# Routing and expert products of three layers in one block, with units computed before the weights are known

## What was changed

In layers 0, 2 and 3 `route` and `run_experts` become one block, `routed_experts`. Casts and logits come first; then TensorE issues the gate and up products of the first K units (10, 12 and 13) between the steps of the routing. For these and the next four units ScalarE also copies U out of PSUM, GpSimd multiplies silu and up, and VectorE applies the weights; from then on the work is divided as before. From unit K on each unit is followed by two down products until they have caught up. The rings for silu and h are longer, layer 2 has five weight buffers in place of three, GpSimd makes some of the low parts of the weights, and `keep_clock` issues fewer products.

```diff
-                keep_clock(nc, g, inv[2], 6, P)
+                keep_clock(nc, g, inv[2], 3, P)
...
-                keep_clock(nc, g, turn_idle, 24, P)
+                keep_clock(nc, g, turn_idle, 17, P)
...
-def run_experts(nc, g, name, x, gates, experts, hidden, W, gate_index, base=None, resident=None):
...
-    HB, SB, LEAD, WB, GB = 4, 4, 2, 3, 4
+    E, NH, NT = experts, hidden // P, N // P
+    FIRST, SECOND, K = early
+    COPIED = K + 4
+    SB, HB, LEAD, WB, GB = K + 4, 10, 2, W.buffers if W else 0, 3 if capacity is not None else 4
...
-        t = ph.sb("t", [P, NBLK, TB])
+        sg, uu, h = ph.sb("sg", [P, SB, TB]), ph.sb("uu", [P, COPIED, TB]), ph.sb("h", [P, HB, TB])
...
+                sp.wait_ge(s["gates_out"], 2)
+                sp.dma_start(gates_out, gT[:, :]).then_inc(s["gates_stored"], 16)
+                sp.wait_ge(s["gates_stored"], 16)
                 for e in range(E):
                     k = e % GB
                     if e >= GB:
-                        sp.wait_ge(s["gated"], U * (e - GB + 1))
-                    sp.dma_start(gate[:, k, :], gates[e:e + 1, :].partition_broadcast(P).rearrange("p o n -> p (o n)")).then_inc(gate_loaded[k], 16)
+                        sp.wait_ge(s["h_ready"], U * (e - GB + 1))
...
-                    if n >= 2:
+                    if 2 <= n < COPIED + 2:
+                        pe.wait_ge(s["u_copied"], n - 1)
+                    elif n >= 2:
                         pe.wait_ge(s["h_ready"], n - 1)
...
-                for n in range(TOTAL + LEAD):
-                    if n < TOTAL:
-                        gate_up(n)
-                    if n >= LEAD:
-                        down(n - LEAD)
+                for t in range(NT):
+                    last = nc.tensor.matmul(logits[:, t * E:(t + 1) * E], x[:, t * P:(t + 1) * P], w, start=True, stop=True)
+                last.then_inc(s["scored"], 1)
+                for n in range(FIRST):
+                    gate_up(n)
+                if capacity is not None:
+                    pe.wait_ge(slots_ready, 1)
+                    nc.tensor.matmul(totals, g.ones[:, :], flat(slots), start=True, stop=True).then_inc(ranked, 1)
+                    nc.tensor.matmul(ranks, g.part("tri"), flat(slots), start=True, stop=True).then_inc(ranked, 1)
+                for n in range(FIRST, SECOND):
+                    gate_up(n)
+                pe.wait_ge(s["shifted"], 2)
+                for t in range(NT):
+                    last = nc.tensor.transpose(Y[0:E, t // 4, (t % 4) * P:(t % 4 + 1) * P], ex[:, t, :], g.ident[:, :])
+                    if t == 7:
+                        last.then_inc(s["turned"], 1)
+                last.then_inc(s["turned"], 1)
+                for n in range(SECOND, K):
+                    gate_up(n)
+                downs = 0
+                for n in range(K, TOTAL):
+                    gate_up(n)
+                    for _ in range(2):
+                        if downs <= n - LEAD:
+                            down(downs)
+                            downs += 1
+                for n in range(downs, TOTAL):
+                    down(n)

...
+                def copy_gates():
+                    act.wait_ge(s["turned"], 1)
+                    nc.scalar.activation(gT[:, 0:2 * BANK].rearrange("e (x n) -> e x n", n=BANK), Y[0:E, 0:2, :], ACT.Copy).then_inc(s["gates_out"], 1)
                 weights_high(0)
                 for b in range(NBLK):
                     nc.scalar.activation(xh[:, block(b)], x[:, block(b)], ACT.Copy).then_inc(s["x_high"], 1)
+                act.wait_ge(s["shifted"], 1)
+                nc.scalar.activation(ex[:, :, :], ex[:, :, :], ACT.Exp).then_inc(s["exp_done"], 1)
                 for n in range(TOTAL):
+                    if n == SECOND:
+                        copy_gates()
                     act.wait_ge(s["g_full"], n + 1)
                     if n >= SB:
                         act.wait_ge(s["h_ready"], n - SB + 1)
                     nc.scalar.activation(sg[:, n % SB, :], G[n % 2][:, 0:TB], ACT.Silu).then_inc(s["silu_done"], 1)
+                    if n < COPIED:
+                        act.wait_ge(s["u_full"], n + 1)
+                        nc.scalar.activation(uu[:, n, :], UP[n % 2][:, 0:TB], ACT.Copy).then_inc(s["u_copied"], 1)
                     if n % U == 0 and n // U + 1 < E:
                         weights_high(n // U + 1)

             @blk.gpsimd
             def _(pool):
-                for n in range(TOTAL):
+                def weights_low(e):
+                    pool.wait_ge(s["w_high"], e + 1)
+                    nc.gpsimd.tensor_tensor(wl[:, e % 2, :], pair_of(e), wh[:, e % 2, :].bitcast(F32), ALU.subtract).then_inc(s["w_low"], 1)
+                split = 0
+                for e in range(1, (K + 1) // U + 1):
+                    weights_low(e)
+                    split = e
+                pool.wait_ge(s["shifted"], 2)
+                for n in range(COPIED):
+                    pool.wait_ge(s["silu_done"], n + 1)
+                    pool.wait_ge(s["u_copied"], n + 1)
+                    part = sg[:, n % SB, :]
+                    nc.gpsimd.tensor_tensor(part, part, uu[:, n, :], ALU.mult).then_inc(s["joined"], 1)
+                for n in range(COPIED, TOTAL):
                     e, b = n // U, n % U // NH
-                    if n % U == 0:
+                    if n % U == 0 or n == COPIED:
                         pool.wait_ge(gate_loaded[e % GB], 16 * (e // GB + 1))
                     pool.wait_ge(s["silu_done"], n + 1)
                     part = sg[:, n % SB, :]
...
+                dve.wait_ge(s["scored"], 1)
+                src = logits[:, 0:NT * E].rearrange("p (t e) -> p t e", e=E)
+                if bias is None:
+                    ordered(V.tensor_copy(L[:, :, :], src))
+                else:
+                    ordered(V.tensor_tensor(L[:, :, :], src, bias.unsqueeze(1).to_broadcast([P, NT, E]), ALU.add))
+                largest()
...
+                V.tensor_tensor(ex[:, :, :], ex[:, :, :], wide(r[:, :].unsqueeze(2)), ALU.mult).then_inc(s["shifted"], 1)
+                dve.wait_ge(s["turned"], 2)
+                V.tensor_copy(gT[:, 2 * BANK:3 * BANK], Y[0:E, 2, :])
+                V.tensor_copy(gT[:, 3 * BANK:N], Y[0:E, 3, 0:N - 3 * BANK]).then_inc(s["gates_out"], 1)
+                split = (K + 1) // U
                 for n in range(TOTAL):
-                    dve.wait_ge(s["gated"], n + 1)
-                    dve.wait_ge(s["u_full"], n + 1)
+                    e, b = n // U, n % U // NH
+                    value = sg[:, n % SB, :]
+                    if n < COPIED:
+                        if n % U == 0:
+                            dve.wait_ge(gate_loaded[e % GB], 16 * (e // GB + 1))
+                        dve.wait_ge(s["joined"], n + 1)
+                        factor = gate[:, e % GB, block(b)]
+                    else:
+                        dve.wait_ge(s["gated"], n - COPIED + 1)
+                        dve.wait_ge(s["u_full"], n + 1)
+                        factor = UP[n % 2][:, 0:TB]
                     if n >= HB:
                         dve.wait_ge(s["h_used"], n - HB + 1)
-                    nc.vector.tensor_tensor(h[:, n % HB, :], sg[:, n % SB, :], UP[n % 2][:, 0:TB], ALU.mult).then_inc(s["h_ready"], 1)
-                    if n % U == 0 and n // U + 1 < E:
+                    V.tensor_tensor(h[:, n % HB, :], value, factor, ALU.mult).then_inc(s["h_ready"], 1)
+                    if n % U == 0 and split < n // U + 1 < E:
                         weights_low(n // U + 1)
...
-        route(nc, g, "f0r", g.HT, g.part("f0_w"), g.part("f0_b"), 8, 2, g.gates[0:8, :])
-        run_experts(nc, g, "f0", g.HT, g.gates, 8, 256, W, 4)
+        routed_experts(nc, g, "f0", g.HT, g.part("f0_w"), g.part("f0_b"), 8, 2, g.gates[0:8, :], 256, W, 4, (0, 4, 10))
...
-        W = ExpertWeights(ph, 32, P, 3, sources)
+        W = ExpertWeights(ph, 32, P, 5, sources)
...
-        route(nc, g, "f2r", g.HT, g.part("f2_w"), g.part("f2_b"), 32, 4, g.gates[0:32, :], carry=carry[:, :])
-        run_experts(nc, g, "f2", g.HT, g.gates, 32, P, W, 6, base=h0)
+        routed_experts(nc, g, "f2", g.HT, g.part("f2_w"), g.part("f2_b"), 32, 4, g.gates[0:32, :], P, W, 6, (0, 7, 12), base=h0, carry=carry[:, :])
...
-        route(nc, g, "f3r", g.HT, g.part("f3_w"), None, E, 2, g.gates[0:E, :], capacity=int(1.25 * N / E))
-        run_experts(nc, g, "f3", g.HT, g.gates, E, H, None, 7, resident=(lambda which, e, c: WT[:, e, which, c, :], lambda e: WT[:, e, 0:2, :, :].rearrange("p m c d -> p (m c d)")))
+        routed_experts(nc, g, "f3", g.HT, g.part("f3_w"), None, E, 2, g.gates[0:E, :], H, None, 7, (6, 9, 13), capacity=int(1.25 * N / E), resident=(lambda which, e, c: WT[:, e, which, c, :], lambda e: WT[:, e, 0:2, :, :].rearrange("p m c d -> p (m c d)")))
```

(128 more changed lines are left out.)

## The computation

```python
logits = jnp.einsum('bsh,he->bse', x, Wr) + br
routing_weights, expert_indices = jax.lax.top_k(logits, TOP_K)
routing_weights = jax.nn.softmax(routing_weights, axis=-1)
c = jnp.sum(jax.nn.one_hot(expert_indices, E, dtype=x.dtype) * routing_weights[..., None], axis=-2)
gate = jnp.einsum('bsh,ehi->besi', x, W1)
up = jnp.einsum('bsh,ehi->besi', x, W3)
h = jax.nn.silu(gate) * up
y = jnp.einsum('besi,eih->besh', h, W2)
out = jnp.einsum('bse,besh->bsh', c, y)
```

## Where the time went without the edit

| | |
|---|---|
| median of 3 executions | 2066.21 us (2065.88 to 2076.31) |
| profiled execution, its span | 2066.11 us, 2064.3 us |
| PE, DVE, ACT, POOL busy | 91%, 54%, 35%, 44% |
| layer 0: first logit product, first expert product | 183.5 us, 201.6 us |
| layer 2: the same | 1289.9 us, 1311.7 us |
| layer 3: the same | 1900.9 us, 1926.2 us |
| 220 to 360 us (experts of layer 0): PE busy, granted clock | 130.0 of 140 us, 0.97 |
| 184 to 206 us (its routing and first units): the same | 15.8 of 22 us, 0.80 |
| first products of layer 0 (202.5 to 206.6 us), later ones: distance | 0.37 us, 0.20 us |
| layer 0: ACT silu of 448 columns, POOL product with the weights | 0.55 us, 1.15 us |

### One profiled run, no edit

One profiled execution on the slowest core, in us unless ns is written; L12 is line 12 of the kernel. 1 busy time (PEld: TensorE's weight loads), 2 busy tenths in 40 slices (PEclk: granted clock), 3 DMA queues, 4 the chain that ended last, 5 costly groups with the idle time before them and its releaser, 6 DMA issues. The chain is left out here.

```text
span 2064.3 us, 30456 instructions
## 1 busy us (share of the span) xinstructions
PE 1881.3 (91%) x11378; PEld 1392.5 (67%) x11378; DVE 1106.0 (54%) x1929; ACT 730.1 (35%) x1492; POOL 902.3 (44%) x875
## 2 busy tenths in 40 slices
PE   4997998899789999979898988899998999999798
PEld 2777775888677777754546556677775666667676
DVE  2443332599437888857688584433333444434433
ACT  2443332688424444324304023233332322232332
POOL 0000662577205777633354441355552555442364
PEclk9998999999769999989999999899998999999899
DMA  8882211000010121100000000343432222211210
GB/s 322 340 356 68 98 42 42 1 0 0 7 29 36 67 66 35 34 19 1 35 0 2 0 1 17 120 151 134 148 134 106 90 90 90 67 54 62 95 50 18
DMA packets 49967, 156.28 MB, mean 76 GB/s; under 512 B 4423, under 2 KB 27060, under 8 KB 49188
## 3 DMA queue, kind: packets, MB, share of 16 engines
q1 hardware_dynamic: 49828, 154.44, 20.3%
HBM read 153.10 MB, written 1.32 MB: 75 GB/s over the span
## 5 line engine op out<-in xcount | busy, mean ns | idle before, releaser
L1967 POOL TENSOR_TENSOR f_sg<-f_sg,f_gate 128x448 f32<-128x448 f32 x256 | 300.5, 1174 | 368.6 <-ACT f_sg L1955 246.8
L1984 DVE TENSOR_TENSOR f_h<-f_sg,f_U 128x448 f32<-128x448 f32 x256 | 159.2, 622 | 326.6 <-POOL f_sg L1967 326.6
L1955 ACT ACTIVATE f_sg<-f_G 128x448 f32<-128x448 f32 x256 | 139.7, 546 | 342.3 <-PE f_G L1896 342.2
L2723 POOL TENSOR_SCALAR x_v<-x_v 125x512 f32<-125x512 f32 x96 | 139.9, 1486 | 143.8 <-DVE x_v L2870 143.8
L1894 PE MATMUL f_G<-f_xh,f_wh 128*128 128x448 f32 x256 | 181.3, 708 | 18.9 <-DVE f_xl L1978 18.9
L2111 ACT ACTIVATE f_sg<-f_zc,f1w_vec 128x448 f32<-128x448 f32 x128 | 85.9, 671 | 140.7 <-DVE f_zc L2126 140.3
L2870 DVE TENSOR_TENSOR x_v<-x_kv,x_bvb 125x512 f32<-125x512 f32 x96 | 66.4, 692 | 110.6 <-PE x_kv L2760 110.6
L2839 ACT ACTIVATE x_kT<-x_kv,pack 128x500 f32<-128x500 f32 x96 | 65.0, 677 | 159.9 <-PE x_kv L2749 158.2
L2078 PE MATMUL f_Y<-f_h,f1w_raw 128*128 128x448 f32 x256 | 117.3, 541 | 0.1
L1930 PE MATMUL f_Y<-f_h,f2h_raw 128*128 128x448 f32 x256 | 116.7, 538 | 0.4 <-DVE f_h L1984 0.4
L2126 DVE TENSOR_SCALAR f_zc<-f_G,f_low,f_high 128x448 f32<-128x448 f32 x128 | 94.6, 740 | 37.3 <-PE f_G L2033 35.7
(11 more groups left out here) (451 smaller groups left out, 4365.1 us busy)
## 6 DMA issues: line engine op xcount, KB each, us to landing
f_gate<-gates SPq DMA_DIRECT2D x56, 896.0 KB, 5.0
x_ctxT<-in_ctxT_dram SPq DMA_DIRECT2D x32, 1500.0 KB, 10.7
x_ctx<-in_ctx_rows_dram SPq DMA_DIRECT2D x16, 1536.0 KB, 9.8
f1w_raw<-in_L_ffn_W_dram SPq DMA_DIRECT2D x16, 256.0 KB, 2.9
f2h_raw<-in_L_ffn_W_up_dram SPq DMA_DIRECT2D x64, 64.0 KB, 1.9
f0w_raw<-in_L_ffn_W_dram SPq DMA_DIRECT2D x24, 128.0 KB, 2.2
f3w_WT<-in_f_weights_dram SPq DMA_DIRECT2D x2, 1536.0 KB, 7.8
x1f_cT<-in_cT_x1f_dram SPq DMA_DIRECT2D x1, 2048.0 KB, 8.1
```

Of the source, the lines that this page charges most:

```text
L1955: nc.scalar.activation(sg[:, n % SB, :], G[n % 2][:, 0:TB], ACT.Silu).then_inc(s["silu_done"], 1)
L1967: nc.gpsimd.tensor_tensor(part, part, gate[:, e % GB, block(b)], ALU.mult).then_inc(s["gated"], 1)
L1984: nc.vector.tensor_tensor(h[:, n % HB, :], sg[:, n % SB, :], UP[n % 2][:, 0:TB], ALU.mult).then_inc(s["h_ready"], 1)
L2723: nc.gpsimd.tensor_scalar(vm, vm, 0.0, None, ALU.max).then_inc(s["vals_ready"], 1)
```

## A guess before measuring

TensorE was taken to set the pace of the expert products, idle for them during routing. 38 + 7 - 3 = 42 us for three layers, plus 5 us for shorter clock products, gave 47 us: 2020 us, range 2006 to 2036.

## On the chip

Run time went down by 1.4%.

| | before | with the change |
|---|---|---|
| median | 2068.68 us (4 runs, 2065.88 to 2076.31) | 2040.65 us (4 runs, 2037.91 to 2043.60) |
| profiled execution, its span | 2066.11 us, 2064.3 us | 2042.71 us, 2040.9 us |

The ratio is 0.9862, with a 95% interval of 0.9843 to 0.9881: 28 us faster. The forecast was 2020 us with a range up to 2036 us, so the direction was right and the size was not.

What follows compares the result with a forecast made beforehand.

Steps and rivals of the forecast that it cites:

- The main cause of the gain: Layers 0, 2, 3: units 0 to K-1 (10, 12, 13) run their six products during the routing; net 38 us.
- The way of counting: Units of products done by the first h: two in the old kernel, K+1 in the new, in layers 0, 2, 3.
- The step that failed: Each net early unit in layers 0, 2 and 3 (9, 11 and 12) saves 1.2 us, 38 us together.
- The forecast of 13.2 us in layer 2 and 14.4 us in layer 3: Net gain by the first h in these layers: 11 and 12 units of 1.2 us.
- the term of 38 us: Net 9, 11 and 12 units of 1.2 us gained by the first h in the three layers.
- the way to lose: GpSimd's products and VectorE's routing slow each other; 256 units take 2.2 us each, 60 us back, about 2080 us; slower 0.02.
- 7 us for products no longer at the 1.2 GHz level: First units of each layer: products no longer 0.37 instead of 0.20 us apart, 2.4 us per layer, 7 us in all.
- 3 us of idle time and late transposes: Loss over three layers: TensorE idle 1 us each before the first down product; transposes 1 to 3 us later, casts about offsetting.
- 7 - 3: Three layers: 7 us gained from products leaving the 1.2 GHz level, less 3 us of TensorE idle time.
- The 5 us for shorter filler products: Ten normalisations and the second layer's routing: shorter clock products let inverse products start earlier, 5 us less some lost clock.

## Afterwards

### Why the prediction had the direction right and the size wrong

**The main cause of the gain was named rightly: units computed while the routing weights are made and travel.** The kernel fell from 2068.7 to 2040.7 us. With the early units taken out and the merged block kept, it took 2064.1 us, and the kernel before 2069.9 us in the runs taken beside it. Its three blocks summed to 599.6 us, those of the change to 572.5 us, those of before to 600.7 us. So the early units are worth 23 us in the medians and 27 us in the blocks.

**The way of counting held.** The forecast counted up to the first h, which needs the weights in any order, and took eleven, thirteen and fourteen units of products by then, a net of 9, 11 and 12 units of 1.2 us, 38 us. The traces show 10.7, 13.0 and 14.0 units by the first h, and 1.7, 1.8 and 1.7 before. In layer 0 the stretch from the first h to the start of the last down product fell from 124.9 to 114.0 us, by 10.9 us, where 9 units are worth 10.8 us.

**The step that failed: in layers 2 and 3 those units were not worth their 1.2 us, since VectorE, slowed by GpSimd, could not carry them away.** From the first h to the start of the last down product, in us:

| layer | before | change | change without the early product of silu and up |
|---|---|---|---|
| 0 | 124.9 | 114.0 | 113.3 |
| 2 | 250.4 | 246.9 | 236.3 |
| 3 | 124.5 | 113.7 | 109.7 |

The forecast of 13.2 us in layer 2 and 14.4 us in layer 3 came true only without that product (14.1 and 14.8 us); with it they gave 3.5 and 10.8 us. So the term of 38 us measured 25 us. A product of two SBUF tiles on VectorE took 1.54 us while GpSimd multiplied SBUF tiles too, and 0.62 us when GpSimd was quiet, in the kernel without GpSimd's product and in the change itself as soon as GpSimd's run had ended. GpSimd's own rose from 1.15 us ahead of the first h of layer 2 to 1.51 us beside VectorE's. In layer 2 the cast for unit 16 stood behind thirteen h of 1.45 us in VectorE's queue, and TensorE stood 5.81 us. In the first 25 us from the first h of layer 2 TensorE was busy 17.5 us at a granted clock of 0.80 in the change, and 24.2 us at 1.00 without the product: the waits cost a second time, since the products behind them were 0.37 us apart. Without the product the three blocks were 14.7 us shorter.

The forecast did name this slowing as the way to lose, but spread it thinly over 256 units and priced it at 60 us, and left it out of its sum. It acts on the 47 early units alone, since all others multiply by a tile in PSUM and keep 0.62 us.

The Trainium skill, "SBUF — State Buffer", section "Who interferes with whom", says that a VectorE instruction with two SBUF inputs contends with a GpSimd instruction that reads SBUF, while one with at most one SBUF input, outside the modes that use both port pairs, does not. This case's trace agrees: 1.54 us against 0.62 us by the operands and by GpSimd's state, and no slowing of the PSUM form. The section "SBUF: two separate sides" of the same page of the Trainium skill has the shared ports as a lock that one side holds for a whole instruction. Alone, GpSimd's products started 1.11 us apart and VectorE's 0.54 us apart, 1.65 us for one after the other; side by side in layer 2 a pair took 1.47 us. So the trace is near this rule, but does not bear out a lock over the full length of both.

Removing the last wait showed how far it was a symptom. With the cast for expert 4 moved ahead, TensorE waited 3.85 us for the h of unit 16 instead, and the kernel took 2041.5 us. GpSimd had started its product for that unit 5.4 us before VectorE came to the h. So in layer 2 it was VectorE's queue of slow h that held TensorE, and not the place of the sixteen products in GpSimd's queue. How much of the 14.7 us would come back with all of the arithmetic and no slowing stays open. With the product made on VectorE the early h took about 0.6 us, but the kernel took 2044.7 us, held by a GpSimd cast of 4.67 us and by the order of the products.

**A term that was counted twice.** The forecast added 7 us for products no longer at the 1.2 GHz level. In the kernel before, 38 of the first expert products of the three layers followed 0.37 us behind the last one, 28 of them ahead of the first h, and a count of the units done by the first h already holds these. Nor did the level go away: the change still has 22 such distances (7, 7 and 8). In layer 0 the 28 logit products took 5.03 us instead of 3.26 us as well, though 3.27 and 3.29 us in two other kernels with the same code up to there. The forecast's next term, 3 us of idle time and late transposes, was of the same kind. What the two of them stood for, the way from the end of the normalisation to the first h, came out at 4 us less in the three layers together (22.5, 26.9 and 29.7 us before; 22.0, 25.3 and 27.9 us after). That this equals 7 - 3 is luck: without early units the way took 19.8, 24.6 and 28.0 us, so the merged block shortened it by 6.7 us and the early units gave 2.7 us back.

**The 5 us for shorter filler products did not come.** The inverse products did start 1.2 us earlier in six of the ten normalisations, but they ran longer, and the ten normalisations took 138.1 us against 138.0 us. With six fillers restored the kernel took 2040.8 us against 2040.7 us. What was gained ahead of the inverse products was lost in them: over the ten normalisations they took 44.7 and 43.2 us in the two profiled kernels with six fillers and 47.8 to 51.8 us in the six with three, with more of them at the 1.2 GHz level. In layer 0 of the change they took 5.69 us at a granted clock of 0.57, and with six fillers restored 3.84 us at 0.85. Layer 1's routing took 1.7 us less.

**What is left open.** The stages with unchanged code took 1302.5 us in the profiled execution before and 1308.9 us after, and 1304.1 to 1309.9 us in the others, with TensorE at its lower level longer in some. The kernel without the early product in any layer was 23 us faster than the change, of which the blocks show 14.7 us. Of the other 9 us, 7 lie in the attention and the routing of layer 1 (221.9 and 18.2 us, against 225.7 and 21.4 us in the change). The kernel with the product on VectorE, which leaves nothing out, had 222.1 and 18.2 us there, so these 7 us do not need the product left out. What sets them is not shown.

### What to carry to other kernels

When a stretch of waiting is filled with the bottleneck engine's work, cost every other engine that must carry that work on, in the stretch behind it: here TensorE's early units were worth 1.2 us each only where GpSimd and VectorE did not stay busy on SBUF tiles side by side. A product that is cheap with one operand in PSUM has to be priced again when that operand is copied to SBUF and GpSimd is busy. Before moving the last wait of a chain, look at what stands behind it: moving it here gained nothing.

### What the runs showed of the hardware that was not expected

VectorE and GpSimd slow each other: an SBUF product of VectorE rose from 0.62 to 1.54 us beside GpSimd's products, which rose from 1.15 to 1.51 us themselves. With the product moved to VectorE the cost lay on one side alone: a cast of GpSimd rose from 0.74 to 4.67 us beside eight SBUF products of VectorE in a row, which still started every 0.54 us.

A filler that delays what follows need not cost anything: over ten normalisations the 308 inverse products took 43.2 and 44.7 us behind six filler products each and 47.8 to 51.8 us behind three, and the two kernels that differ in this alone took the same time.
